# A graph layer on one core: the ring of gathered rows holds 24 chunks in place of 84

**Profiler page.** One profiled execution on the slowest core, in us unless ns is written; L12 is line 12 of the kernel. 1 busy time (PEld: TensorE's weight loads), 2 busy tenths in 40 slices (PEclk: granted clock), 3 DMA queues, 4 the chain that ended last, 5 costly groups with the idle time before them and its releaser, 6 DMA issues. The chain is left out here.

```text
span 802.0 us, 11397 instructions
## 1 busy us (share of the span) xinstructions
PE 557.8 (70%) x3151; PEld 441.7 (55%) x3151; DVE 446.4 (56%) x1927; ACT 303.2 (38%) x789; POOL 403.5 (50%) x424
## 2 busy tenths in 40 slices
PE   2054011069742979888678886978897988999995
PEld 0033001048631767666557675756675776778784
DVE  8880100048812777776566757565554555566765
ACT  0000000025311535444234544535453544566566
POOL 5777777520375656660756666556565666100000
PEclk9998555559955989998879999889997999999998
DMA  2421211123312434453334443444444444433433
GB/s 76 120 56 52 62 52 52 43 60 101 104 52 63 127 113 128 132 150 95 102 93 134 123 133 110 123 114 132 115 136 112 131 123 134 119 105 101 116 104 93
DMA packets 122933, 82.12 MB, mean 102 GB/s; under 512 B 15374, under 2 KB 115894, under 8 KB 122840
## 3 DMA queue, kind: packets, MB, share of 16 engines
q1 hardware_dynamic: 109208, 53.63, 23.7%
q0 software_dynamic: 13664, 27.77, 12.9%
HBM read 55.44 MB, written 26.71 MB: 102 GB/s over the span
## 5 line engine op out<-in xcount | busy, mean ns | idle before, releaser
L467 POOL DMA_INDIRECT ring<-in_x,chunk_src x391 | 378.7, 968 | 271.7 <-issue 110.9
L994 ACT COPY sums_t<-bank 128x496 f32 x131 | 74.8, 571 | 423.9 <-remote 202.2
L893 PE MATMUL bank<-pick,ring 128*128 128x192 f32 (+2 forms) x782 | 231.9, 437 | 4.0 <-DMA ring<-in_x,chunk_src 4.0
L739 DVE SCALAR_TENSOR_TENSOR y<-bank,x_in 128x384 f32<-128x384 f32 x131 | 72.6, 554 | 215.7 <-remote 173.2
L912 PE MATMUL bank<-wsum_t,x_t 128*128 128x128 f32 (+1 forms) x782 | 175.4, 307 | 15.2 <-issue 15.2
L913 PE MATMUL bank<-wn_t,sums_t 128*128 128x128 f32 (+1 forms) x782 | 160.8, 287 | 24.2 <-issue 24.2
L1021 ACT ACTIVATE result<-y,minus_mean,rstd 128x128 f32<-128x128 f32 x391 | 163.4, 486 | 0.0
L893 PEld LDWEIGHTS bank<-pick,ring 128*128 128x128 f32 x782 | 146.1, 210 | 19.0 <-issue 4.3
L912 PEld LDWEIGHTS bank<-wsum_t,x_t 128*128 128x128 f32 (+1 forms) x782 | 126.6, 203 | 40.0 <-issue 39.8
L913 PEld LDWEIGHTS bank<-wn_t,sums_t 128*128 128x128 f32 (+1 forms) x782 | 127.6, 204 | 24.8 <-issue 24.8
L887 PE MATMUL bank<-carry,ring 128*128 128x1 f32 x260 | 44.6, 241 | 106.8 <-DVE pick L728 77.8
(11 more groups left out here) (122 smaller groups left out, 207.9 us busy)
## 6 DMA issues: line engine op xcount, KB each, us to landing
x_in<-in_x SPq DMA_DIRECT2D x130, 192.0 KB
out<-result SPq DMA_DIRECT2D x130, 192.0 KB
ring<-in_x,chunk_src POOLq DMA_INDIRECT x391
degrees_t<-degrees_dram SPq DMA_DIRECT2D x130, 2.2 KB
dst_padded<-in_dst SPq DMA_DIRECT2D x1, 390.6 KB
src_padded<-in_src SPq DMA_DIRECT2D x1, 390.6 KB
edge_src<-in_src SPq DMA_DIRECT2D x1, 390.6 KB
edge_dst<-in_dst SPq DMA_DIRECT2D x1, 390.6 KB
```

What stands on the lines that cost most here:

```text
L467: nc.gpsimd.indirect_dma_start(ring[:, c % RING, :], None, x, bass.IndirectOffsetOnAxis(ap=chunk_src[:, c:c + 1], axis=0)).then_inc(gather ...
L739: v.scalar_tensor_tensor(y[tau % DEEP][0:rows, 0:tiles, :], h_bank[b][0:rows, 0:tiles * DIM].rearrange("p (q d) -> p q d", q=tiles), 0.0, ...
L893: ins = mm(sums[:, lo:hi], ring[:, c % RING, :], pick[tau % DEEP][:, PICK_AT[q]:PICK_AT[q] + hi - lo], start=(tau == 0 and q == 0), stop=( ...
L994: nc.scalar.copy(sums_t[:, bass.ds(at, SPAN)], sum_bank[tau % SUM_BANKS][:, 0:SPAN]).then_inc(sums_placed, 1)
```

**Starting point.**

- time, 3 runs: median 804.39 us (798.32 to 804.57)
- profiled execution: 803.84 us, span 802.0 us
- TensorE busy: 557.8 us (70%)
- VectorE busy: 446.4 us (56%)
- GpSimd busy: 403.5 us (50%), of them 378.7 us in the 391 gathers
- ScalarE busy: 303.2 us (38%)
- mean granted TensorE clock: 0.865

**Task.**

```python
def ref(x, src, dst, W_self, b_self, W_neigh, b_neigh):
    h_self = x @ W_self.T + b_self
    messages = x[src] @ W_neigh.T + b_neigh
    h_neigh = segment_sum(messages, dst, num_segments=50000)
    y = x + relu(h_self + h_neigh)
    m, v = y.mean(-1), y.var(-1)
    return (y - m) / sqrt(v + 1e-5)
```

**Change tried.** The ring has 24 places (8 groups) in place of 84 (28 groups). Both users of the constant follow it: the place of a chunk is `c % RING`, and from chunk `RING` on GpSimd waits for TensorE. The gather of group g used to wait until group g-27 was summed; it now waits until group g-7 is summed. Nothing else differs.

```diff
@@ -74,7 +74,7 @@
 TIGHT_LOW = 14
 TIGHT_HIGH = 117
 
-RING = 84
+RING = 24
 GATHER_SEMS = 8
 SUM_BANKS = 3
 LOAD = 4
```

**Outcome.** Run time went down by 12.7%.

| | before | 24 places |
|---|---|---|
| time, median | 804.48 us (798.32 to 807.9, 4 runs) | 700.39 us (698.46 to 707.67, 4 runs) |
| ratio | | 0.873, 95% interval 0.8648 to 0.8812 |
| profiled execution, span | 802.0 us | 698.8 us |
| TensorE busy | 557.8 us (70%) | 550.2 us (79%) |
| GpSimd in gathers | 378.7 us | 383.7 us |

A forecast was written before the change was run, and what follows sets the result against it. It took the worst stretch as engines starved by unbroken gathers, not arithmetic: 802 - 75 - 20 + 18 + 7 = 732 us, or 712 us counted by groups. Forecast 720 us, range 682 to 768.

The forecast's parts named there:

- held up by an unbroken row of gathers: Between 68 and 160 us: the other engines stand idle 20 to 60 us at a time while GpSimd gathers without a pause.
- the stall ends because the ring runs full: At about 155 us GpSimd stops on a full ring; VectorE wakes 8 us later, after 61.93 us of idleness.
- GpSimd stops at 80 us after 33 chunks: First row of gathers, from 38 us: with 24 places it ends at about 80 us, not 155; 75 us go.
- The refill of the ring behind 205 us: Behind 205 us: GpSimd's refilling of the ring, with its slow groups, goes too, saving about 20 us.
- the quiet stretch without gathers: Behind 178 us: spreading the gathers out loses this stretch, costing some 7 us.
- Later groups were already limited by the full ring, so their pace stays: Later groups: already limited by the full ring, so no change of pace and no term in the sum.
- The prediction's other count: Whole run: 126 groups at 4.9 us from 88 us on, less 6, plus 13 us of tail, give 712 us.
- The shorter end without gathers: End of the kernel: the part without gathers shrinks from 27 groups to 7, costing 12 to 18 us.
- the two counts: Whole run: summing gains and costs from 802 us gives 732 us; counting groups at 4.9 us gives 712 us.
- The reason given for the stall: Between 68 and 160 us: gathers starve the other engines, most likely of their instructions; no separate size given.
- The rival: Each of 125 groups: TensorE waits about 0.8 us for bursty gathers, about 825 us; slower by over 1% had chance 0.05.

**Why the prediction was right.**

**The cause of the outcome.** While GpSimd issues indirect DMAs in a row without having to wait for TensorE, the other engines hardly move. (A group is three chunks, gathered by three such DMAs and then summed by TensorE; the lead is how many groups GpSimd may be ahead.) In the kernel before, its first row, from 38 to 155 us, filled a ring of 84 places, and between 80 and 120 us TensorE had 8 matmuls on the ring; with 24 places it had 64. The gain is the wait on TensorE that now comes early: with 84 places kept and only the allowed lead cut to 7 groups the kernel took 698.4 us, against 700.4 us for the change. Each group that GpSimd gathers beyond those that TensorE has consumed costs, by this account, about the time of its three gathers, 3 x 1.25 = 3.75 us, in which the others stand, and gives back 1.1 us later, when TensorE sums a group with no gathers beside it (22 us over the 20 groups by which the end differs).

**A count bears this out.** I counted in each trace the groups that TensorE summed in stretches of over 12 us without a gather; that is the lead that had to be built at some time.

| kernel | groups without gathers beside them | span, us |
|---|---|---|
| 24 places | 7 | 698.8 |
| 84 places, lead of 7 | 7 | 697.3 |
| 48 places | 15 | 716.5 |
| lead widened slowly to 27 | 27 | 771.0 |
| lead widened at once behind chunk 99 | 32 | 770.7 |
| as before, a small operation ahead of every gather | 37 | 795.5 |
| before | 40 | 802.0 |

From 7 to 40 groups the span grows by 103.2 us, 3.1 us a group; the account above gives 3.75 - 1.1 = 2.65 us, so over the whole it is good to half a microsecond a group. The kernels between scatter more (2.2 us a group for 48 places, 3.6 us for the slow widening). With half of the rows per gather the count is 7 and 39 groups for 24 and 84 places and the spans are 743.8 and 847.6 us, 3.2 us a group. The count says nothing of a kernel in which TensorE waits for gathers: with a wait for the landing of each group the count was 2 and the span 844.0 us.

**TensorE, VectorE and ScalarE are held up by an unbroken row of gathers, and the stall ends because the ring runs full: right.** With the lead held at 7 groups to chunk 99 and then allowed to be 27, the stall came at 200 us in place of 68 us, so it does not belong to the start. With 48 places the row ended at 111 us, and ScalarE was back at 119.6 us.

**With 24 places GpSimd stops at 80 us after 33 chunks, and 75 us of the stall go: right in kind, a little small.** The row ended after 30 gathers, at 76 us, and ScalarE's copy of the sums of group 5 came 82.0 us earlier. The 33 chunks took the fourth group as summed by then. Its last matmul had ended at 66.1 us, but GpSimd and ScalarE went on behind it only at 81.5 to 82.1 us.

**The refill of the ring behind 205 us goes too, 20 us, and the loss of the quiet stretch without gathers costs 7 us: mis-sized.** That is 13 us net. The copy of group 25 was ahead of the kernel before by 111.7 us against 82.0 us at group 5, so these two are worth 29.7 us. The kernel before has a 15.3 us and a 17.3 us wait there (205 to 258 us):

```profile
ACT sums_t L994 <- remote: 35.2, 3, 17.3
POOL ring L467 <- DVE chunk_dst L668: 32.4, 1, 32.4
...
DVE y L739 <- remote: 15.3, 1, 15.3
```

GpSimd had waited 32.4 us for the second list of chunks, TensorE had used up eight groups meanwhile, and a ring of 84 places let GpSimd refill them in one row of 33 gathers.

**Later groups were already limited by the full ring, so their pace stays: this step failed for one stretch.** At the third list of chunks the same happens once more. The waits of the kernel before between 380 and 410 us:

```profile
POOL ring L467 <- DVE chunk_dst L668: 19.9, 1, 19.9
ACT sums_t L994 <- remote: 10.4, 1, 10.4
DVE y L739 <- remote: 8.1, 1, 8.1
```

About 15 us were lost there (110.1 us ahead at group 42, 125.0 us at group 50), and the sum had nothing for them. Outside it the step holds: from group 50 to 100 the changed kernel's advance went from 125.0 to 125.6 us. The prediction's other count took 4.9 us a group, for which its rows (4.6 us beside gathers) give no reason; from group 5 to 100 the changed kernel took 4.8 us.

**The shorter end without gathers costs 12 to 18 us: measured 22 us** (125.6 us ahead at group 100, 103.2 at group 130). In all 82 + 30 + 13 - 22 = 103 us (the 13 are the 15 of the third list less 1.6 us lost between groups 25 and 42), where the two counts had 70 and 90; the likeliest value, 720 us, was 20 us high, inside the range given (682 to 768). That the total came so near owes something to errors of opposite sign: the gains were put too low by 7, 17 and 13 us, the cost of the end by 4 to 10 us.

**The reason given for the stall, that the engines starve of their instructions: not borne out.** The DMA queues of the kernel before between 68 and 155 us:

```profile
q0 software_dynamic: 2221, 4.58, 18.3%
q1 hardware_dynamic: 418, 0.20, 0.8%
```

There is no packet of an instruction queue. The Trainium skill, page Runtime: NRT & Kernel Launch, section Instruction fetch mechanics, says that an engine refills its instructions in blocks by its own DMA queue; the trace shows such packets (8,192 and 16,384 bytes), the last ahead of the stall at 44.4 us and the next at 164.7 us, when TensorE moves again. That alone would not rule out a fetch that was asked for and held back. But with the small operation ahead of every gather four such packets fell into the row of gathers from 39 to 137 us and took 0.36 to 0.95 us, as elsewhere in the traces (0.3 to 1.8 us), while the stall went on, and VectorE and ScalarE ran what followed at once whenever they were released.

What is slow is TensorE and what comes from it. From the timeline of the kernel before:

```profile
97.58 0.56 DVE L739 SCALAR_TENSOR_TENSOR y<-bank,x_in 128x384 f32<-128x384 f32 x1 [39.43 <-remote]
98.05 1.10 DVE L728 TENSOR_SCALAR pick<-columns,local 128x192 f32<-128x192 f32 x3
99.20 0.59 PE L887 MATMUL bank<-carry,ring 128*128 128x1 f32 x2 [22.33 <-issue]
119.99 0.57 ACT L994 COPY sums_t<-bank 128x496 f32 x1 [56.30 <-remote]
128.31 0.48 ACT L1002 COPY x_t<-bank 128x384 f32<-128x384 f32 x1 [7.74 <-remote]
128.88 0.47 PE L908 MATMUL bank<-bias,degrees_t 12*128 12x384 bf16 x1 [20.52 <-issue]
```

VectorE at 97.58 us waited for the product of the first group alone, whose last matmul had ended at 63.1 us by the trace: 34.5 us. ScalarE at 119.99 us waited for the sum of the fourth group, whose last matmul had ended at 66.1 us: 54 us. Its copy at 128.31 us waited for transposes that had ended at 66.4 us: 62 us. The signals took effect in the order in which TensorE gave them. Where TensorE waited for the others, it went on at once, in the same row of gathers: 0.1 us behind VectorE's `pick` at 99.2 us, 0.1 us behind ScalarE's copy at 128.9 us. Over the whole run ScalarE, where it waited for a sum, followed TensorE by 0.1 us in the median. TensorE's own matmuls of one product, with nothing to wait for, started 1.3 to 3.5 us apart from 67.5 to 76.5 us. So the stall is one of TensorE, of its own steps and of its signals to the others; VectorE and ScalarE stand because they wait for it. Which path of the chip is taken up is open. That the recording of the trace has a part in it is not excluded, for every time here comes from an execution with records.

**The rival, that a lead of seven groups is too short and the time about 825 us: did not come.** TensorE waited for a gather once, for 4.0 us, as before:

```profile
L893 PE MATMUL bank<-pick,ring 128*128 128x192 f32 (+2 forms) x782 | 233.0, 439 | 4.0 <-DMA ring<-in_x,chunk_src 4.0
```

When GpSimd had to wait for the landing of each group before it gathered the next, TensorE's waits on gathers did decide: 838.9 us, with 212.6 us of such waits.

**What to carry to other kernels.**

A producer that may run far ahead is not free if its work slows the consumer: look, in stretches of some 40 us, whether the consumer's instructions drop to nothing while the producer fills its buffers, and bound the lead by a wait on the consumer. The bound can be a wait alone, without a smaller buffer. Here 7 groups of lead were enough; three gathers (3.75 us) take less than a group of TensorE (4.8 us). A shorter lead was not tried.
After every wait of the producer for something else, it refills what its bound allows, and the stall comes back; widening the bound slowly spreads that cost and does not save it (770.4 us, against 772.5 us when it was widened at once behind chunk 99).

**What the runs showed of the hardware.**

- A gather of 128 rows keeps GpSimd for 0.94 us (median; 0.97 us in the mean), and in the first row the next starts 1.25 us behind it. With 64 rows it is 0.95 us in the mean and 1.22 us from one to the next: its cost on GpSimd hardly follows the rows.
- In the long row of gathers of the kernel before the DMA engines were only 0.17 to 0.20 busy, yet TensorE, VectorE and ScalarE stood for 20 to 62 us at a time.
- In that row signals of TensorE took effect 34 to 62 us behind the end of the matmul that gives them, and those of VectorE and ScalarE to TensorE within 0.1 us.
- The Trainium skill, page SBUF — State Buffer, section SBUF: two separate sides, says that among the engines only the port pair shared by VectorE and GpSimd makes one wait for the other, and that TensorE and ScalarE never wait there. The trace agrees in so far as that pair is not the reason for TensorE's slowness: in the changed kernel VectorE ran nothing between 58.6 and 81.4 us, and TensorE's matmuls of one product still started 2.0 to 2.8 us apart from 67.4 us on.
- The stall does not end with the last gather: VectorE woke 5 us (24 places) to 8 us (before) behind its end.
- Through the long stall of the kernel before the granted TensorE clock was 0.50 (its level of 1.2 GHz) from 72.7 us on but for 3.4 us, and it came back to 1.00 at 181.9 us, after TensorE had worked again from 165 us on. With the stall cut short the mean rose from 0.865 to 0.933, but TensorE's busy time fell by only 7.6 us, so this is a small part of the 104 us.
